# A row of attention scores by way of DRAM, and another order of h and output tiles

**Trace summary.** The page is one execution under the profiler, slowest core; times in us unless marked ns, Lnnn a source line. Parts: engine busy times, 40 slices in busy tenths (PEclk is TensorE's granted clock), DMA queues, the critical chain, the costliest instruction groups (busy, mean ns, idle before and its releaser), DMA issues.

```text
span 516.9 us, 10263 instructions
## 1 busy us (share of the span) xinstructions
PE 495.5 (96%) x3547; PEld 463.7 (90%) x3547; DVE 393.9 (76%) x989; ACT 355.6 (69%) x707; POOL 311.4 (60%) x469
## 2 busy tenths in 40 slices
PE   4697999999999999999999999999999999999996
PEld 4586998999999899999989899998989999998985
DVE  4665888878788787878888777887878786877755
ACT  3645967677685867769586777958676785957642
POOL 2333683938477493847748394865839385573924
PEclk9977999999999999999999999999999999999999
DMA  8101002020201102020110202020020101001011
GB/s 292 34 1 41 2 21 63 3 81 2 83 0 39 46 2 82 1 82 1 47 37 2 82 2 82 0 62 23 1 82 2 42 2 42 1 1 42 2 42 42
DMA packets 18590, 19.54 MB, mean 38 GB/s; under 512 B 614, under 2 KB 18026, under 8 KB 18538
## 3 DMA queue, kind: packets, MB, share of 16 engines
q1 hardware_dynamic: 18538, 18.88, 11.6%
HBM read 10.49 MB, written 8.39 MB: 37 GB/s over the span
## 4 chain that ended last, share of the span: by engine, by line
PE 92%; DVE 2%; ACT 2%; POOL 1%; issue 1%; DMA 1%; DVEq 0%; ACTq 0%; POOLq 0%
PE ps_C L738 9%; PE ps_C L734 9%; PE ps_C L739 9%; PE ps_D L739 8%; PE ps_D L738 8%; PE ps_D L734 8%; PE ps_A L752 5%; PE ps_A L734 4%; PE ps_A L738 4%; PE ps_A L739 4%; PE ps_B L761 3%; PE ps_A L837 3%; PE ps_A L838 3%; PE ps_A L843 3%; PE ps_C L827 3%; PE ps_B L734 2%
## 5 line engine op out<-in xcount | busy, mean ns | idle before, releaser
L265 POOL TENSOR_SCALAR att<-att,row_inv 128x512 f32<-128x512 f32 x64 | 44.5, 695 | 131.8 <-DVE row_inv L529 131.7
L273 POOL TENSOR_TENSOR rel_lo<-rel,rel_hi 128x512 fp32r<-128x512 f32 x64 | 81.5, 1306 | 7.7 <-ACT rel_hi L393 7.5
L337 ACT ACTIVATE g<-x1p,bias,rstd 128x256 f32<-128x256 f32 x64 | 34.8, 591 | 45.0 <-POOL bias L253 45.0
L738 PE MATMUL ps_C<-h_lo,attT_hi 128*128 128x256 f32 x256 | 64.9, 285 | 0.0
L739 PE MATMUL ps_C<-h_hi,attT_lo 128*128 128x256 f32 x256 | 64.6, 283 | 0.0
L739 PE MATMUL ps_D<-v_hi,rel_lo 128*128 128x256 f32 x240 | 60.1, 283 | 0.0
L738 PE MATMUL ps_D<-v_lo,rel_hi 128*128 128x256 f32 x240 | 60.1, 283 | 0.0
L365 ACT ACTIVATE att<-e,minus_max 128x512 f32<-128x512 f32 x64 | 46.4, 724 | 16.7 <-DVE minus_max L523 16.7
L533 DVE TENSOR_TENSOR attT_lo<-ps_A,attT_hi 128x512 fp32r<-128x512 f32 x64 | 42.7, 689 | 14.7 <-ACT attT_hi L370 14.7
L738 PEld LDWEIGHTS ps_C<-h_lo,attT_hi 128*128 128x128 f32 x256 | 48.7, 190 | 0.1
L739 PEld LDWEIGHTS ps_C<-h_hi,attT_lo 128*128 128x128 f32 x256 | 48.8, 191 | 0.0
(11 more groups left out here) (138 smaller groups left out, 1532.4 us busy)
## 6 DMA issues: line engine op xcount, KB each, us to landing
x_sb<-in_x SPq DMA_DIRECT2D x16, 512.0 KB, 4.7
out<-y_out SPq DMA_DIRECT2D x15, 512.0 KB, 3.2
adj_sb<-in_adj SPq DMA_DIRECT2D x1, 1024.0 KB, 7.9
out<-y_out SPq DMA_DIRECT2D x2, 256.0 KB, 2.2
w_stage<-in_L_gnn_W SPq DMA_DIRECT2D x1, 256.0 KB
w_stage<-in_L_gnn_Wv SPq DMA_DIRECT2D x1, 256.0 KB, 4.9
w_stage<-in_L_gnn_Wq SPq DMA_DIRECT2D x1, 256.0 KB, 5.1
w_stage<-in_L_gnn_Wk SPq DMA_DIRECT2D x1, 256.0 KB, 5.3
```

Of the source, the lines that this page charges most:

```text
L265: pool.tensor_scalar(att[:, t, :], att[:, t, :], row_inv[:, t:t + 1], 1.0, ALU.mult, ALU.mult).then_inc(scaled[t], 1)
L273: pool.tensor_tensor(rel_lo[:, t, :], rel[:, t, :], rel_hi[:, t, :].bitcast(F32), ALU.subtract).then_inc(rel_lo_done[t], 1)
L738: pe.matmul(dst, lhs[k][0], rhs[k][1], start=False, stop=False)
```

**Timings so far.**

| | before |
|---|---|
| median of 3 runs | 517.03 us (516.28 to 517.27) |
| profiled execution's own time | 518.65 us |
| its span in the trace | 516.9 us |
| granted TensorE clock, mean | 0.986 |
| TensorE busy (PE) | 495.5 us, 96% |
| VectorE busy (DVE) | 393.9 us, 76% |
| ScalarE busy (ACT) | 355.6 us, 69% |
| GpSimd busy (POOL) | 311.4 us, 60% |
| chain that ended last | PE 92%, DVE 2%, ACT 2%, POOL 1% |

**Computes.**

```python
def layer0(x, W, a, beta, mask):            # graph attention
    h = einsum('bnc,cf->bnf', x, W)
    s1, s2 = h @ a[:F, 0], h @ a[F:, 0]
    e = leaky_relu(s1[:, :, None] + s2[:, None, :], 0.2) * mask
    att = softmax(e, axis=2)
    return elu(att @ h + beta * h)

def layer1(x, adjacency, Wq, Wk, Wv):       # relations
    q, k, v = x @ Wq.T, x @ Wk.T, x @ Wv.T
    rel = adjacency.T * (q @ k.T)
    rel = rel / norm(rel, axis=2, keepdims=True)
    return rel @ v

x = x + layer0(relu(layernorm(x)), W, a, beta, adj)
x = x + layer1(relu(layernorm(x)), adj, Wq, Wk, Wv)
```

**Change tried.** For every graph but graph 0 the row of s2 is written to DRAM and read back from there onto all 128 partitions. For graph 0 four transposes into another bank of PSUM stay. On TensorE h tiles 2 and 3 go behind the four y tiles, h tiles 0 and 1 between output tiles 0 and 1, and output tile 3 behind the transposes of g. The lists of ScalarE and VectorE are reordered with this, and the scores use both halves of bank B.

```diff
+    s2_dram = nc.dram_tensor("s2_dram", (B, P, NT), F32, kind="Internal").ap()
-        s_sb = sb("s_sb", [NT, 2])
+        s_sb = sb("s_sb", [2, NT])
+        s2_row = sb("s2_row", [N])
-        s2_ps = ps_B[:, 0, :]
-        z_ps = [ps_B[:, 1, :], ps_D[:, 0, :]]
+        s2_row_by_tile = s2_row.rearrange("p (n t) -> p t n", t=NT)
+        first_s2_ps = ps_C[:, 0, :].rearrange("p (t n) -> p t n", t=NT)
+        z_ps = [ps_B[:, 0, :], ps_B[:, 1, :]]
...
 # SyncE
             def step(last, cur, nxt, later, coming):
                 if coming:
                     load_x(coming)
+                if nxt and nxt.index > 0:
+                    for p in range(2):
+                        sp.wait_ge(s_copied[p], nxt.now)
+                    sp.dma_start(s2_dram[nxt.index], s_sb[:, 1, :]).then_inc(s2_out, DMA)
+                    sp.wait_ge(s2_out, nxt.dma_before)
+                    sp.wait_ge(z_done[NT - 1], nxt.before)
+                    sp.dma_start(s2_row[:], s2_dram[nxt.index].rearrange("(o p) t -> o (p t)", o=1).to_broadcast([P, N])).then_inc(
+                        s2_in, DMA)
...
 # ScalarE
             def scores(t, b):
+                if t == 0 and b.index == 0:
+                    act.wait_ge(first_s2_done, 1)
+                if t == 0 and b.index > 0:
+                    act.wait_ge(s2_in, b.dma_before)
                 if t == 0:
-                    act.wait_ge(s2_done, b.now)
-                if t == 1:
-                    wait(act, out_added[0], b.before - 1)
+                    act.wait_ge(h_lo_done[1], b.now)
...
                     exp_of_y(1, cur)
+                if nxt:
+                    upper_h(1, nxt)
+                if cur:
                     normalise1(0, cur)
+                if nxt:
+                    upper_h(0, nxt)
                 if later:
                     normalise0(later)
                 if cur:
                     normalise1(1, cur)
-                if nxt:
-                    upper_h(0, nxt)
-                if cur:
                     upper_gT(0, cur)
                     upper_gT(1, cur)
-                if nxt:
-                    upper_h(1, nxt)
-                if cur:
                     upper_tT(0, cur)
                     upper_tT(1, cur)
...
 # VectorE
                     statistics1(1, cur)
+                if nxt:
+                    copy_s(1, nxt)
+                    lower_h(1, nxt)
+                    copy_s(0, nxt)
+                    lower_h(0, nxt)
                 if last:
                     sum_norms(last)
                 if coming:
                     statistics0(coming)
+                if cur:
+                    lower_gT(0, cur)
+                    lower_gT(1, cur)
                 if last:
                     output(0, last)
                     output(1, last)
-                if nxt:
-                    copy_s(0, nxt)
-                    lower_h(0, nxt)
-                if cur:
-                    lower_gT(0, cur)
-                    lower_gT(1, cur)
-                if nxt:
-                    copy_s(1, nxt)
-                    lower_h(1, nxt)
...
 # TensorE
                     y_tile(3, cur)
+                if nxt:
...
+                    h_tile(2, nxt)
+                    h_tile(3, nxt)
                 if last and not last.final:
-                    out_product((0, 1), last)
+                    out_product((0,), last)
+                if nxt:
+                    h_tile(0, nxt)
+                    h_tile(1, nxt)
+                if last and not last.final:
+                    out_product((1,), last)
                     turn_sum_sq(last, cur)
-                    out_product((2, 3), last)
+                    out_product((2,), last)
...
-                    h_tile(0, nxt)
-                    h_tile(1, nxt)
                 if cur:
                     turn_g(cur)
-                if nxt:
-                    h_tile(2, nxt)
-                    h_tile(3, nxt)
+                if last and not last.final:
+                    out_product((3,), last)
                 if cur:
                     t_product(cur, nxt)
-                if nxt:
-                    turn_s2(nxt)
...
+                if nxt and nxt.index == 0:
+                    turn_first_s2()
```

More of the change, by code:

```diff
@@ L169, in build @@
         h_hi_done, h_lo_done = sems("h_hi_done", 2), sems("h_lo_done", 2)
-        s2_done = sem("s2_done")
+        first_s2_done, s2_out, s2_in = sem("first_s2_done"), sem("s2_out"), sem("s2_in")
         z_done, e_done, max_done = sems("z_done", NT), sems("e_done", NT), sems("max_done", NT)
@@ L350, in scores @@
             def scores(t, b):
+                if t == 0 and b.index == 0:
+                    act.wait_ge(first_s2_done, 1)
+                if t == 0 and b.index > 0:
+                    act.wait_ge(s2_in, b.dma_before)
                 if t == 0:
-                    act.wait_ge(s2_done, b.now)
-                if t == 1:
-                    wait(act, out_added[0], b.before - 1)
+                    act.wait_ge(h_lo_done[1], b.now)
                 if t > 1:
                     act.wait_ge(e_done[t - 2], b.now)
-                act.activation(z_ps[t % 2], s2_ps, ACT.Prelu, bias=s_sb[:, t, 0:1],
-                               alpha=LEAK).then_inc(z_done[t], 1)
+                act.activation(z_ps[t % 2].rearrange("p (t n) -> p t n", t=NT), s2_row_by_tile if b.index else first_s2_ps,
+                               ACT.Prelu, bias=s_sb[:, 0, t:t + 1], alpha=LEAK).then_inc(z_done[t], 1)
             def exponent(t, b):
@@ L509, in copy_s @@
                 dve.wait_ge(h_done[p], b.now)
-                dve.tensor_copy(s_sb[:, two(p), :], h_ps[p][:, :, C:C + 2]).then_inc(s_copied[p], 1)
+                dve.tensor_copy(s_sb[:, :, two(p)], h_ps[p][:, :, C:C + 2].rearrange("p t k -> p k t")).then_inc(s_copied[p], 1)
             def lower_h(p, b):
@@ L755, in turn_h0 @@
             def turn_h0(b):
-                wait(pe, z_done[NT - 1], b.before)
-                wait(pe, e_done[2], b.before)
+                for t in (2, 3):
+                    wait(pe, e_done[t], b.before)
                 pe.wait_ge(h0_done, b.now)
@@ L767, in y_tile @@
                 if t == 0:
+                    if b.index == 0:
+                        pe.wait_ge(z_done[NT - 1], 1)
                     for p in range(2):
@@ L809, in h_tile @@
             def h_tile(t, b):
-                if t == 0:
+                if t % 2 == 0:
                     for c in range(CT):
@@ L844, in t_product, with turn_first_s2 @@
                     mm.then_inc(t_done[c], 1)
-            def turn_s2(b):
+            def turn_first_s2():
+                pe.wait_ge(beta_copied, 1)
                 for p in range(2):
-                    pe.wait_ge(h_lo_done[p], b.now)
+                    pe.wait_ge(s_copied[p], 1)
                 for t in range(NT):
-                    tr = pe.transpose(s2_ps[:, cols(t)], s_sb[:, t, 1:2].to_broadcast([P, P]), ident[:])
-                tr.then_inc(s2_done, 1)
+                    tr = pe.transpose(first_s2_ps[:, t, :], s_sb[:, 1, t:t + 1].to_broadcast([P, P]), ident[:])
+                tr.then_inc(first_s2_done, 1)
             def v_product(b):
@@ L860, in v_product, with rel_product @@
                         mm.then_inc(v_done[m // 2], 1)
-            def rel_product(b, nxt):
+            def rel_product(b):
                 for k in range(CT):
@@ L868, in rel_product @@
                     if r == 3:
-                        if nxt:
-                            pe.wait_ge(e_done[3], nxt.now)
-                        else:
-                            wait(pe, out_added[0], b.before)
+                        wait(pe, out_added[0], b.before)
                     product(rel_ps[r], [both(gT_hi, gT_lo, k, cols(r)) for k in range(CT)],
@@ L888, in step @@
                     y_tile(3, cur)
-                if last and not last.final:
-                    out_product((0, 1), last)
+                if nxt:
+                    if nxt.index == 0:
+                        make_WvT()
+                        pe.wait_ge(W_ext_done, 1)
+                    h_tile(2, nxt)
+                    h_tile(3, nxt)
+                if last and not last.final:
+                    out_product((0,), last)
[4 more added lines that the diff above has]
+                    out_product((1,), last)
                     turn_sum_sq(last, cur)
-                    out_product((2, 3), last)
+                    out_product((2,), last)
                 if last and last.final:
@@ L898, in step @@
                     final_out_product((2, 3), last)
-                if nxt:
-                    if nxt.index == 0:
-                        make_WvT()
-                        pe.wait_ge(W_ext_done, 1)
-                    h_tile(0, nxt)
-                    h_tile(1, nxt)
                 if cur:
                     turn_g(cur)
-                if nxt:
-                    h_tile(2, nxt)
-                    h_tile(3, nxt)
```

(11 more changed lines are left out.)

**Predicted.** The prediction took TensorE to bound the kernel: 517.0 us, less 5 us for the transposes of s2, plus 12 us of waiting for g, gave about 524 us. It predicted 523.5 us, range 517.5 to 528.0.

**After the run.** New time over old: 1.059, so slower.

The changed kernel takes 547.28 us (546.16 to 547.41, 4 runs), the kernel before beside it 516.65 us (515.20 to 517.27, 4 runs): 1.059 times as long, 95% interval 1.0565 to 1.0619. The profiled execution took 546.16 us, its span is 544.3 us, the granted TensorE clock 0.991.

The account below looks back on a forecast made before the run.

Parts of the forecast that it names:

- TensorE bounds the kernel: Mid-run TensorE's rows follow each other without idle time; one graph takes about 30 us, so only its stream or waits count.
- Saved: 0.35 us for each of 15 graphs, about 5 us: On TensorE the four transposes of s2 leave the stream, 0.35 us; over 15 graphs about 5 us saved.
- Added: 0.85 us of waiting for g in each of 14 graphs, 12 us: Casts of h ahead of normalise1(1) on ScalarE delay g's second half; TensorE waits about 0.85 us in 14 graphs, 12 us.
- forecast for 255.95 us: On ScalarE two casts of h at about 0.5 us pitch move normalise1(1)'s end from 254.84 to about 255.95.
- The way through DRAM is hidden: s is complete at about 252.4; two transfers, even at 4.7 us each, end at 261.8, near first scores at about 261.3.
- The first and last graphs cancel: At the run's two ends the gains and losses of the first and last graphs about cancel, adding nothing to the sum.
- The way in which it could end at 512 us: ScalarE reaches normalise1(1) early enough that g costs TensorE nothing; only the saving is left, 512 us; chance of faster 0.14.
- ScalarE's 2.84 us: ScalarE's idle time, unusable by the first cast of h: its copy of s waits behind VectorE's statistics ending at 250.71.

**Why the prediction was wrong.**

The prediction was 523.5 us, in a range of 517.5 to 528.0; the kernel takes 547.28 us. It had the sign, and most of its terms, but it left out the term that became the largest.

- **TensorE bounds the kernel, so a microsecond counts only if its stream gets shorter or has to wait.** As a rule this held: what the change cost came as waits of TensorE. But the prediction looked for waits only at g and at the landing of the row. In the changed kernel the chain that ended last is ScalarE's in 39% and TensorE's in 35%, where it was TensorE's in 92% before.
- **Left out: how the scores read the row.** This is the step that failed, and the main cause of the 547.28 us. The prediction asked only whether the row would land in time ("the way through DRAM should be hidden"), and put the work of the score activations at what it had been, without a reason. The row comes back from DRAM with the four tiles of a node position side by side, and the score activations read every fourth float, a step of 16 bytes. They take 1.19 us each in place of 0.66 us, 2.1 us a graph. ScalarE has no idle time there, so the last masked maximum, VectorE's mask of rel tile 1 behind it, and the next transposes of att come late: TensorE lost 1.56 us at each turn from one graph to the next. With the row read in its own order and nothing else changed (which puts s2 in the wrong columns, and so tells of time alone) the activations took 0.68 us and the kernel 524.13 us. So the step cost about 23 us by the medians, and 19 us between the two traced executions. At a step of two floats the activations took 0.72 us and the kernel 523.85 us (one run).
- That 524.13 us lies within a microsecond of the 523.5 us forecast without this term is partly luck: g cost less than forecast, and the first and last graphs cost something where nothing was forecast.
- **Saved: 0.35 us for each of 15 graphs, about 5 us.** Right in size in the middle of the run: with the row read in its own order and the second half of g normalised earlier, a graph took 29.57 us against 29.91 us before.
- **Added: 0.85 us of waiting for g in each of 14 graphs, 12 us.** Right in mechanism, and a little large: the trace shows 0.74 us, about 10 us in 14 graphs. With the second half of g normalised ahead of the later graph's x a graph got 0.76 us shorter and the kernel took 534.32 us, 13.0 us less. The end of that half was forecast for 255.95 us, and came at 255.80 on the same scale.
- **The way through DRAM is hidden.** Right: the row landed about 2.7 us ahead of the first scores, and with the row read in its own order and g normalised earlier the kernel took 514.99 us, with no wait of ScalarE for the row. One reason given was not right: both transfers were called much smaller than a load of 512 KB, but the load of the row writes 256 KB and took 4.2 us of that load's 4.7 us. The store took 1.4 us.
- **The first and last graphs cancel.** Not quite: with those same two edits TensorE waited 4.2 us for the first att and 4.0 us for g in the first and last graphs, 8.2 us in place of 5.5 us before, and of about 5 us saved in the middle the medians of the times kept 2.2 us.
- **The way in which it could end at 512 us**, if g cost nothing: the kernel with both edits came near it, at 514.99 us, 0.9957 times the kernel before (0.9939 to 0.9976). An earlier g alone was not enough, at 534.32 us: the order in which the row is read had to be changed too.

**What to carry to other kernels.**

When an operand moves to another place, cost its readers anew: the step with which they read counts as much as the time at which the data lands. Let the transfer lay a row down in the order in which it is read, so that the step of 16 bytes falls on the transfer and not on an engine; whether a store to DRAM in that order would stay hidden wasn't tried here. And when work is put into an engine's idle time, look whether it can run there: the casts of h could not use ScalarE's 2.84 us, as they waited for VectorE, and took their time from what stood behind them.

**What the runs showed of the hardware.**

ScalarE read 512 floats on each partition from SBUF in 0.68 us at a step of one, 0.72 us at a step of two, and 1.19 us at a step of four; from PSUM at a step of one it was 0.64 us. The excess of the step of four over the step of one, 0.51 us over 512 elements, is about 1 ns an element. From issue to landing, a store of 2 KB to DRAM took 1.4 us and a load of the row onto 128 partitions, 256 KB written, 4.2 us (medians of 15), nearly as long as that of 512 KB of x at 4.7 us.
